# Attention in a fused transformer layer: other slots for loads, row maxima and scatters

## The edit

The first pass of the next head starts at slot 6 of a head where it was slot 8 (so 30 of its 40 pieces, and not 25, lie before its own slot 0). ScalarE issues the six loads of queries and keys in slots 1 to 3 and that of the values in slot 4 (before: slots 3 to 5, and 6). The values count on a semaphore of their own (lv), which TensorE awaits at the first product with the values, not with the queries and keys ahead of the first pass. The maxima's way back follows their store after one slot (before: two), and in SyncE's stream it stands ahead of the next store of maxima. The scaling of a head's output on VectorE comes one slot earlier. GpSimd's scatters are put in slots with no mask, split, sum or low part, in the first ten heads instead of the first four. The semaphores row_at, move_at, pool_at and load_at, which nobody waits for, become one.

```diff
-        PV_LAG, ROW_LAG, BOUNCE_LAG, LOAD_FROM = 2, 1, 3, 3
-        S1_FROM = 8
+        PV_LAG, ROW_LAG, BOUNCE_LAG, LOAD_FROM = 2, 1, 2, 1
+        S1_FROM = 6
-        MUL_LAG, HI_LAG, LO_LAG, KEEP_LAG = (PV_LAG + d for d in (12, 14, 15, 17))
+        MUL_LAG, HI_LAG, LO_LAG, KEEP_LAG = (PV_LAG + d for d in (11, 14, 15, 17))
...
 # SyncE, heads()
-                    hk = kk - ROW_LAG
-                    if 0 <= hk and (hk < HPB * NU or more):
-                        for ahead, n in slot_pieces(hk % NU):
-                            if n in CHUNK_END and (hk // NU + ahead < HPB or more):
-                                max_row(j * HPB + hk // NU + ahead, (hk // NU + ahead) % 2, CHUNK_END[n])
                     hk = kk - BOUNCE_LAG
                     if 0 <= hk and (hk < HPB * NU or more):
                         for ahead, n in slot_pieces(hk % NU):
                             if n in CHUNK_END and (hk // NU + ahead < HPB or more):
                                 w, c = hk // NU + ahead, CHUNK_END[n]
                                 row_back(j * HPB + w, w % 2, c)
+                    hk = kk - ROW_LAG
+                    if 0 <= hk and (hk < HPB * NU or more):
+                        for ahead, n in slot_pieces(hk % NU):
+                            if n in CHUNK_END and (hk // NU + ahead < HPB or more):
+                                max_row(j * HPB + hk // NU + ahead, (hk // NU + ahead) % 2, CHUNK_END[n])
...
 # GpSimd
+            FREE = [kk for kk in SPAN if kk % NU not in DIAG and kk % NU not in SPLIT
+                    and (kk - ADD_LAG) % NU != HEAD_END and (kk - LO_LAG) % NU != HEAD_END]
+            IDS_IN = -(-TOP * NT // len(FREE))
...
-                    if ids_from is not None and ids_from + n < TOP * NT:
-                        write_id(ids_from + n)
+                    if ids_from is not None and kk in FREE and ids_from + FREE.index(kk) < TOP * NT:
+                        write_id(ids_from + FREE.index(kk))
...
-            heads(0, True, SPAN, 0)
-            heads(1, True, SPAN, len(SPAN))
+            for it in range(IDS_IN):
+                heads(it, True, SPAN, it * len(FREE))
...
 # ScalarE, load_part() and loads()
-                    act.dma_start(v_sb[u], v_dram[ds(bh, 1), :, :, :].rearrange("o r j f -> (o r) j f")).then_inc(s[f"ld{u}"], 16)
+                    act.dma_start(v_sb[u], v_dram[ds(bh, 1), :, :, :].rearrange("o r j f -> (o r) j f")).then_inc(s[f"lv{u}"], 16)
-                if n == 8:
+                if n == 10:
...
 # TensorE
                         if p_ in DIAG:
                             pe.wait_ge(s["mask_done"], count((it * 2 + pu) * ND + DIAG[p_] + 1))
+                            if p_ == 0:
+                                pe.wait_ge(s[f"lv{pu % 2}"], count((it + pu // 2 + 1) * 16))
-            LOADS = 7 * 16
+            LOADS = 6 * 16
```

More of the change, by code:

```diff
@@ L207, in layer_kernel @@
             "k_ps kh_done kl_done vv_ps v_done lg_done dve_rows dve_gates x_out0 x_out1 q_out0 q_out1 k_out0 k_out1 v_out0 v_out1 "
-            "ld0 ld1 b_zero s1_ps s1_done mx_done row_at row_out0 row_out1 row_out2 row_out3 row_in0 row_in1 row_in2 row_in3 s2_ps exp_done pool_at mask_done "
-            "dveM dveN pv_done ot_done ot_out0 ot_out1 sum_done den_in rden_done inv_out inv_in mul_done o_hi_done o_lo_done o_out move_at load_at comb_out comb_in "
+            "ld0 ld1 b_zero s1_ps s1_done mx_done lv0 lv1 row_out0 row_out1 row_out2 row_out3 row_in0 row_in1 row_in2 row_in3 s2_ps exp_done step_at mask_done "
+            "dveM dveN pv_done ot_done ot_out0 ot_out1 sum_done den_in rden_done inv_out inv_in mul_done o_hi_done o_lo_done o_out comb_out comb_in "
             "counted cnt_ps cnt_done placed dveR id_zero id_done ids_in "
@@ L420, in max_row @@
                 sp.wait_ge(s["mx_done"], count(sh * NC + c + 1))
-                sp.sem_inc(s["row_at"], 1)
+                sp.sem_inc(s["step_at"], 1)
                 sp.dma_start(row_dram[ds(sh, 1), c].rearrange("o (r b i) -> (o b) r i", r=CT, i=TR), mxT[0:P:TR // CT, c, :]
@@ L433, in ot_moves @@
                 sp.wait_ge(s["ot_done"], count(hd * NC + c + 1))
-                sp.sem_inc(s["move_at"], 1)
+                sp.sem_inc(s["step_at"], 1)
                 if c == 0:
                     sp.wait_ge(s["mul_done"], count(hd - 1))
-                sp.sem_inc(s["move_at"], 1)
+                sp.sem_inc(s["step_at"], 1)
                 for a in range(2):
@@ L594, in mask @@
                 pool.wait_ge(s["exp_done"], count(exps(it, kk)))
-                pool.sem_inc(s["pool_at"], 1)
+                pool.sem_inc(s["step_at"], 1)
                 both = probs[kk % 4][:, 0:2 * off].rearrange("p (a s) -> p a s", a=2)
@@ L626, in split @@
                     g.tensor_tensor(lo, stage, hi, ALU.subtract).then_inc(s["stage_free"], 1)
+            FREE = [kk for kk in SPAN if kk % NU not in DIAG and kk % NU not in SPLIT
+                    and (kk - ADD_LAG) % NU != HEAD_END and (kk - LO_LAG) % NU != HEAD_END]
+            IDS_IN = -(-TOP * NT // len(FREE))
             def heads(it, more, span, ids_from):
-                for n, kk in enumerate(span):
+                for kk in span:
                     if (kk < 2 * NU or more) and kk % NU in SPLIT:
@@ L639, in heads @@
                         low_part(it * 2 + hk // NU)
-                    if ids_from is not None and ids_from + n < TOP * NT:
-                        write_id(ids_from + n)
+                    if ids_from is not None and kk in FREE and ids_from + FREE.index(kk) < TOP * NT:
+                        write_id(ids_from + FREE.index(kk))
             pool.wait_ge(s["comb_out"], count(16))
             heads(0, True, LEAD, None)
-            heads(0, True, SPAN, 0)
-            heads(1, True, SPAN, len(SPAN))
-            assert 2 * len(SPAN) >= TOP * NT
+            for it in range(IDS_IN):
+                heads(it, True, SPAN, it * len(FREE))
             pool.wait_ge(s["id_done"], 16 * TOP * NT)
             pool.dma_start(ids[:], id_dram.rearrange("(p t) o -> p (t o)", p=P)).then_inc(s["ids_in"], 16)
-            with pool.Fori(2, BH // 2 - 1) as it:
+            with pool.Fori(IDS_IN, BH // 2 - 1) as it:
                 heads(it, True, SPAN, None)
@@ L781, in loads @@
                         load_part(it * 2 + u + 1, (u + 1) % 2, q)
-                if n == 8:
+                if n == 10:
                     act.wait_ge(s["stage_free"], count(it * 2 + u))
-                    act.sem_inc(s["load_at"], 1)
+                    act.sem_inc(s["step_at"], 1)
                     act.dma_start(stage, ew_v[:, ds(it * 2 + u, 1), :].rearrange("p n o -> p (n o)")).then_inc(s["stage_in"], 16)
```

## The program it belongs to

```python
xn = _layernorm(x)                                   # x: 2 x 2048 x 512
x = x + attn(xn) + ffn(xn)
# attn, 16 heads of 32 columns, L = 128:
c      = layernorm(einsum('bhsd,hld->bhsl', xh, Wdkv)) * ln_g + ln_b
q_lat  = einsum('bhsd,hdl->bhsl', xh, einsum('hij,hlj->hil', Wq, Wuk))
scores = einsum('bhsl,bhtl->bhst', q_lat, c) / sqrt(L)
w      = softmax(where(tril, scores, -inf))
oh     = einsum('bhst,bhtd->bhsd', w, einsum('bhsl,hld->bhsd', c, Wuv))
# then two output projections and the bias
# ffn: 8 experts, the best 2 of each token, relu(x @ expert_w + expert_b), mean of the two
```

## The kernel as it stood

| what | before |
|---|---|
| median of 3 runs | 1758.54 us (1756.88 to 1764.27) |
| profiled execution: its time, its span | 1757.49 us, 1755.7 us |
| TensorE busy | 1534.2 us (87%) |
| VectorE busy | 1156.8 us (66%) |
| ScalarE busy | 901.8 us (51%) |
| GpSimd busy | 579.9 us (33%) |
| row maxima of one piece, VectorE (L1037) | 604 ns mean, 1280 of them |
| one scatter of token numbers, GpSimd (L587) | 977 ns mean, 64 of them |
| exponential, ScalarE (L805) | 574 ns mean, 1152 of them |

### One profiled run, no edit

How to read it: one execution, slowest core, us unless ns; L and a number is a source line. 1 busy time by engine, 2 the same in 40 slices (tenths; PEclk the granted TensorE clock), 3 DMA queues, 4 the chain that set the end, 5 groups by cost and what they waited for, 6 DMA issues and landing times.

```text
span 1755.7 us, 44579 instructions
## 1 busy us (share of the span) xinstructions
PE 1534.2 (87%) x12544; PEld 850.5 (48%) x12545; DVE 1156.8 (66%) x2501; ACT 901.8 (51%) x1628; POOL 579.9 (33%) x780
## 2 busy tenths in 40 slices
PE   4777859888999989999998999999999789999878
PEld 2777844444444444444444444444444345555333
DVE  4776777666777777777777777777777334444456
ACT  1656645555666666666665666566666523333000
POOL 1433311776322222222222222222222243333553
PEclk8999978999999999999999999999999989999978
DMA  5468660232222222322222223222322165555687
GB/s 165 151 203 232 204 184 17 60 83 66 63 64 74 77 61 64 80 71 64 62 83 67 64 62 87 65 68 57 90 66 64 41 221 174 173 173 168 203 280 264
DMA packets 161354, 198.26 MB, mean 113 GB/s; under 512 B 45664, under 2 KB 94944, under 8 KB 160896
## 3 DMA queue, kind: packets, MB, share of 16 engines
q1 hardware_dynamic: 124096, 114.99, 22.4%
q10 hardware_dynamic: 24192, 46.72, 9.4%
q0 software_dynamic: 12992, 35.77, 7.0%
HBM read 109.13 MB, written 63.12 MB: 98 GB/s over the span
## 4 chain that ended last, share of the span: by engine, by line
PE 59%; DMA 10%; DVE 10%; issue 9%; SPq 5%; ACTq 3%; ACT 3%; DVEq 0%; another core or an unknown queue 0%; POOL 0%; POOLq 0%
PE PS L1225 20%; PE PS L1278 19%; PE PS L1321 11%; DVE pm L1037 5%; PE PS L1343 5%; DMA arena<-v_rows 5%; ACTq L773 3%; DMA arena<-maxima_rows 2%; DMA arena<-in_x 2%; PE PS L1303 2%; SPq L422 1%; ACT arena L805 1%; DVE mx L1042 1%; SPq L412 1%; DVE mx L1041 1%
## 5 line engine op out<-in xcount | busy, mean ns | idle before, releaser
L1037 DVE TENSOR_REDUCE pm<-PS 128x1 f32<-128x512 f32 (+3 forms) x1280 | 724.0, 604 | 289.1 <-PE PS L1225 277.0
L1225 PE MATMUL PS<-arena 97*64 97x512 f16 (+7 forms) x5120 | 723.6, 353 | 112.5 <-DVE pm L1037 40.2
L805 ACT ACTIVATE arena<-PS 128x512 f32<-128x512 f32 (+1 forms) x1152 | 610.8, 574 | 357.9 <-PE PS L1225 337.1
L1278 PE MATMUL PS<-arena 128*33 128x512 f32 (+3 forms) x2560 | 650.4, 531 | 0.0
L1225 PEld LDWEIGHTS PS<-arena 96*64 96x64 f16 (+1 forms) x5120 | 355.1, 110 | 472.4 <-issue 194.2
L598 POOL TENSOR_SCALAR_AFFINE_SELECT arena<-arena 128x256 f32<-128x256 f32 (+1 forms) x256 | 111.4, 435 | 635.7 <-ACT arena L805 633.5
L1278 PEld LDWEIGHTS PS<-arena 128*33 128x33 f32 x2560 | 167.7, 111 | 83.9 <-POOL arena L598 1.0
L1321 PE MATMUL PS<-w_hi,arena 128*128 x576 | 172.0, 380 | 0.6 <-issue 0.6
L1225 PE MATMUL PS<-later,deny 128*64 128x128 f16 x1024 | 165.3, 222 | 0.0
L824 ACT ACTIVATE arena<-PS 128x1024 f16<-128x1024 f32 x72 | 73.7, 1024 | 151.1 <-PE PS L1303 149.1
L1088 DVE SCALAR_TENSOR_TENSOR arena<-PS,eb_bc 128x512 f32<-128x512 f32 x72 | 49.8, 692 | 128.9 <-PE PS L1321 114.8
(11 more groups left out here) (172 smaller groups left out, 1307.2 us busy)
## 6 DMA issues: line engine op xcount, KB each, us to landing
expert_rows<-arena SPq DMA_DIRECT2D x72, 256.0 KB, 2.0
comb_hl<-arena SPq DMA_DIRECT2D x256, 64.0 KB
arena<-q_pieces ACTq DMA_DIRECT2D x96, 128.0 KB
arena<-k_pieces ACTq DMA_DIRECT2D x96, 128.0 KB
v_rows<-arena SPq DMA_DIRECT2D x8, 1056.0 KB, 7.1
arena<-v_rows ACTq DMA_DIRECT2D x32, 264.0 KB
arena<-in_x SPq DMA_DIRECT2D x8, 1024.0 KB, 7.9
xn_rows<-arena SPq DMA_DIRECT2D x16, 512.0 KB, 6.8
```

The source lines that it names most:

```text
L805: a.activation(probs[kk % 4][:, a_ * CH:a_ * CH + w], PS[:, s2_bank(k, x), 0:w], ACT.Exp, scale=SCALE).then_inc(s["exp_done"], 1)
L1037: v.reduce_max(pm[:, c, r, p:p + 1], PS[:, S1_BANK[n], 0:w], AX).then_inc(s["s1_done"], 1)
L1225: last = t.matmul(PS[h:h + P // 2, bank, cols], lhsT[:, h:h + P // 2], rhs, start=start, stop=stop)
L1278: last = t.matmul(PS[rows_, 6 + c % 2, CH - wds[a]:CH], v_sb[pu % 2][:, j + a, :], probs[pk % 4][:, a * off:a * off + wds[a]], start=p_ in ...
```

## Timing with the edit

Run time went down by 2.8%.

| what | before | after |
|---|---|---|
| median of 8 runs each, side by side | 1756.23 us | 1707.92 us (1703.40 to 1712.38) |
| ratio | | 0.9715, 95% interval 0.9694 to 0.9737: faster |
| span of the profiled execution | 1755.7 us | 1700.4 us |
| TensorE, VectorE, ScalarE, GpSimd busy | 1534.2, 1156.8, 901.8, 579.9 us | 1527.0, 1180.4, 902.8, 580.5 us |
| 10th head: its scaling on VectorE begins at | 656.02 us | 646.47 us |

A head's time is read from VectorE's scaling of its output (L1058 before, L1061 after), which comes once a head: it begins at 656.02 and, 20 heads on, at 1353.93 us before, at 646.47 and 1304.81 us after.

What follows compares the result with a forecast made beforehand. TensorE was taken to set attention's pace, busy 92.09 of 100 us and losing time to waits. From 1758.5 us, minus 41 (waits), minus 5 (scatters), plus 2 (early maxima) gave 1714 us, 8 times in 10 between 1695 and 1737.

Steps and rivals of the forecast that it cites:

- Steps 2 and 5: Attention: values loaded apart and earlier take their 21.6 us wait off the path; scatters: 5 of about 8 us won.
- step 4: Attention: a quarter of the gain, some 14 us, returns as waits, from VectorE's bursts and ScalarE's loads crowding slots 1 to 4.
- 1.: Attention: TensorE's waits for values and returning maxima go, 50.1 us over 1000 us, about 55 us over all 32 heads.
- 3.: Slot 12 of each head: the maxima's 28.5 us wait goes with SyncE's order turned round and chunk 3 ready at slot 5.
- 6.: Before the first head: five more maxima pieces cost about 3 us, less 1 us at the end, so plus 2 us.
- 7.: Diagonal's short slots: six loads delay exponentials 2 us a head, TensorE waits, gain gone, about 1770 us; slower had chance 0.06.

## Afterwards

### Why the prediction was right

The forecast was 1714 us, with a range of 1695 to 1737; measured were 1707.92 us. The main cause of the outcome: two waits of TensorE for transfers in every head, over 20 heads 16.4 us for the values and 20.1 us for the row maxima coming back through DRAM, are both zero after; a head takes 32.92 us for 34.90. That is 39.6 us over those 20 heads; 9.6 us more are gained up to the tenth head and 1.2 us in the last two, together 50.4 us of the 55.3 us between the two profiled spans (48.3 us between the medians). The rest lies in the last stage, whose code is the same and which takes 347 to 354 us in the ten profiles. More than one set of parts of the change brings as much. The earlier loads and the first pass from slot 6, put alone into the kernel before, took 1698.36 us with no wait for a transfer left over 600 to 1300 us. The changed kernel without the start at slot 6 and without the earlier scaling of a head's output, so with the new order, the earlier loads and the thinned scatters, took 1699.28 us; there 0.63 us a head is still waited for at the maxima. So the start at slot 6 is enough beside the earlier loads, but it is not needed for a gain of this size; whether it would do without those loads was not run.

That the sum came so near is luck in part. Steps 2 and 5 below are wrong, and the give-back of step 4 was priced at half of what it is. Without the meeting of VectorE and GpSimd that step 4 tells of the kernel took 1678.37 us, 81 us less than the kernel before on the same chip, where the prediction without its give-back has 58 us. A gain that was larger than forecast and a loss that was larger than forecast made up for each other.

1. "The two waits leave the path, about 55 us over all heads." Right in the outcome: none of the two is left. The 20 heads show 36.5 us of waits gone, 1.83 us a head, of a fall of 1.98 us; the wait for VectorE is 0.17 us longer; the remaining 0.32 us is TensorE's busy time in the profile, whose matmul ends are modelled.

2. "The values apart, and loaded earlier, give back their 21.6 us." Wrong as a price of its own. With the earlier loads alone the kernel took 1764.09 us, nothing faster than before, and that for two reasons. The wait for the maxima further on in the head grew from 1.01 to 1.58 us, since the queue that it hangs on starts ahead of the first wait. And after such waits, of 1.7 to 1.9 us, TensorE was granted half its clock for 3.41 us in four of 20 heads, which took 36.3 to 36.4 us where the others took 34.42 us. The waits of a list were added up as if each were independent.

3. "The maxima's wait comes from SyncE's order; turned round, and with chunk 3 ready at slot 5, it goes." (A head is 20 slots; a chunk is 512 of its rows, one of four whose maxima go through DRAM.) Right that the wait goes, but the order is neither needed for it nor always enough. The order turned round alone took 1731.24 us, with the wait down from 28.5 to 0.3 us over 1000 us. But with the earlier loads and the start at slot 6, which readies chunk 3 two slots sooner, the old order leaves no such wait either. And the new order is not enough beside the earlier loads: with these two and the start at slot 8 the kernel took 1719.69 us, and 0.53 us a head was waited for at the maxima. The whole change but for the start, again at slot 8, took 1757.48 us: the wait for the maxima is 0.53 us a head, VectorE stands 1.27 us a head for the inverses, by which it scales a head's output and which come through the same queue, because the change also took that scaling one slot forward, and 40.9 us pass at half TensorE's clock. With that scaling put back it took 1699.28 us. The earlier scaling is harmless only beside the start at slot 6, a condition that the prediction did not see.

4. "A quarter, 14 us, comes back as waits for VectorE, or behind ScalarE's crowded slots." Something does come back, but for another reason and twice as much. TensorE does not wait for exponentials at all between 300 and 1300 us. Its wait for VectorE rises by 0.17 us a head, and what costs there is one operation: the start at slot 6 moves the end of chunk 1 to slot 11, and there VectorE's small scaling of the maxima runs into GpSimd's split of expert weights into float16 parts and takes 0.83 us for 0.18, in nine of the first heads 2.07 to 2.40 us. With the split held back until that scaling is done the kernel took 1678.37 us, 29.55 us less than the change.

5. "Thinning out the scatters wins 5 us." This step failed. From the first scaling to the tenth the kernel before needs 322.64 us, 8.5 us more than nine of its later heads; the changed one 314.64 us, 18.4 us more. The scatters in slots 11 and 12 push the split right onto the maxima's scaling, in nine heads; with the scatters put back as before that operation exceeds 0.84 us only once. With them put back the kernel took 1704.23 us, and the tenth scaling begins 3.56 us sooner, so the term of minus 5 us was about plus 4 by the profiles. With the split held back and the thinned scatters the excess is 1.8 us (294.61 us against nine times 32.54). So the thinning would have paid without this meeting.

6. "Five more pieces of maxima ahead of the first head cost 2 us." No run shows this term: the first scaling begins at 331.83 us, where it began at 333.38 us before, and in the ten profiles anywhere from 323 to 339 us.

7. "Slower, about 1770 us, if ScalarE's issues hold up the exponentials and the keys." It did not occur: in the changed kernel's list of waits, 300 to 1300 us, there is neither ScalarE nor a load of keys.

Still open: order, shorter lag, earlier scaling and thinned scatters together make the kernel no faster than loads and slot 6 alone, by the ratios 0.9715 against 0.9636 even slower, though the heads are equal at 32.92 us and the tenth scaling comes at 646.47 against 646.90 us. The profiles can't show where those 0.8% are: the profiled execution with loads and slot 6 alone took 1705.03 us, the longest of its four, and that of the change 1702.18 us.

### What to carry to other kernels

Waits that stand in a row are not a sum: before a wait is priced, ask where the chain behind the next one starts; if that is ahead of the first wait, what the first gives back is waited for at the second. A wait can also cost more than its length: after some of 1.7 to 2.3 us here the clock was at half for 3.4 us. A queue that one engine issues in order can be relieved at its source: beside the earlier loads, two slots more of lead took out what reordering took out, and left room for the other transfers in it. And after a shift, look for small operations whose duration changed: one of 0.18 us that had become 0.83 us, and 2.07 us in some heads, cost 29.55 us in all.

### What the runs showed of the hardware

VectorE's TENSOR_SCALAR on 128x4 takes 0.18 us alone and up to 2.08 us when it comes while GpSimd runs a TENSOR_TENSOR; the TENSOR_REDUCE (0.17 us) just before it, begun while GpSimd was busy with the same split (808.52 us, in the operation of 808.38 us), was not lengthened, nor the transpose behind it. Its TENSOR_TENSOR on 128x512, 682 ns beside no split, took 1548 ns on the mean once it met the split. The Trainium skill, page "SBUF — State Buffer", section "Who interferes with whom", has the rule for this: `tensor_scalar` in a two-port mode, and `tensor_tensor` with both inputs in SBUF, share a port pair with GpSimd, and whoever comes second blocks, while `tensor_reduce` doesn't take part. This case's trace agrees in each of the three; that the scaling ran in such a mode it shows only by its being held. It shows besides that the second can be held through two operations of GpSimd that follow closely: from 504.65 to 506.72 us, past the end of the first one at 505.70 us.

TensorE's clock in the changed kernel, by stretches in a head with scatters (window, its length, busy time of TensorE, its weight loads, VectorE, ScalarE and GpSimd, and third from the end the granted clock as a share of 2.4 GHz):

```profile
326.00:331.80 5.80, 3.51 (x34) 2.03 (x32) 5.03 (x8) 2.49 (x5) 5.08 (x5) 1.00 0.23 48
331.80:335.20 3.40, 3.40 (x17) 1.22 (x14) 2.44 (x5) 1.94 (x4) 0.00 (x0) 0.50 0.00 1
335.20:340.00 4.80, 4.80 (x38) 1.93 (x36) 3.04 (x5) 3.14 (x6) 1.16 (x1) 1.00 0.11 28
```

TensorE had stood 2.3 us of the 5.8 us before; then 3.4 us were granted at half the clock (1.2 of 2.4 GHz), and full clock again. The same is seen at 403.4 and 543.4 us, each after a wait of 2.3 us, but not after every one of them. The heads with such a stretch take 36.2 to 36.5 us, those beside them 34.5 to 34.6 us. With the earlier loads alone nine such stretches lie between 300 and 1300 us, and 36.3 to 36.4 us stand against 34.42 us. With the split held back no such stretch is left between 300 and 1300 us.
